# Direct transfers of the first projection split between ScalarE's and SyncE's queues

**Profile.** One profiled execution on the slowest core, in us unless ns is written; L12 is line 12 of the kernel. 1 busy time (PEld: TensorE's weight loads), 2 busy tenths in 40 slices (PEclk: granted clock), 3 DMA queues, 4 the chain that ended last, 5 costly groups with the idle time before them and its releaser, 6 DMA issues. The chain is left out here.

```text
span 641.2 us, 11843 instructions; the slowest of 8 cores (627.8 to 641.2 us)
## 1 busy us (share of the span) xinstructions
PE 552.1 (86%) x4330; PEld 332.9 (52%) x4330; DVE 424.6 (66%) x1602; ACT 299.0 (47%) x532; POOL 160.4 (25%) x239
## 2 busy tenths in 40 slices
PE   3799649999999999999999997789982488999697
PEld 2467324444555555555555554567551266666475
DVE  4575849999788789787667631553641869872652
ACT  1344114555666666666776664233340043445242
POOL 2345211101202412212213667223450000000233
PEclk9799859999999999999999998789995679999899
DMA  8479969970180000000000000000469571000001
GB/s 233 100 172 142 107 124 173 189 183 11 39 231 2 3 1 3 1 1 2 2 2 3 3 3 1 1 1 0 52 115 149 138 191 39 4 2 4 1 17 65
DMA packets 36347, 40.23 MB, mean 63 GB/s; under 512 B 11182, under 2 KB 30110, under 8 KB 36162
## 3 DMA queue, kind: packets, MB, share of 16 engines
q1 hardware_dynamic: 35138, 39.31, 30.4%
q0 software_dynamic: 1152, 0.17, 0.2%
HBM read 26.91 MB, written 9.12 MB: 56 GB/s over the span
## 5 line engine op out<-in xcount | busy, mean ns | idle before, releaser
L933 ACT ACTIVATE full_probs<-full_pS 116x696 f32<-116x696 f32 (+4 forms) x320 | 186.0, 628 | 123.2 <-PE full_pS L861 103.4
L947 DVE TENSOR_REDUCE full_maxes<-full_pM 116x1 f32<-116x444 f32 (+7 forms) x261 | 145.4, 592 | 26.8 <-PE full_pM L823 25.1
L823 PE MATMUL full_pM<-full_k_local,full_q_local 117*116 117x401 bf16 (+10 forms) x352 | 118.2, 348 | 2.3 <-DVE full_maxes L956 1.4
L877 PE MATMUL full_pO<-full_probs,v_far 116*32 116x348 f32 (+4 forms) x1280 | 107.7, 408 | 0.2
L861 PE MATMUL full_pS<-full_q_local,full_k_local 120*116 120x348 bf16 (+4 forms) x512 | 104.3, 282 | 3.0 <-ACT full_probs L933 2.6
L956 DVE CUSTOM_DVE_ANT_0 masked<-full_pM,mask_wide 116x380 bf16<-116x380 f32 (+9 forms) x160 | 83.3, 528 | 28.5 <-issue 27.0
L823 PEld LDWEIGHTS full_pM<-full_k_local,full_q_local 117*116 117x116 bf16 x352 | 43.7, 129 | 66.4 <-DVE full_maxes L947 36.0
L861 PEld LDWEIGHTS full_pS<-full_q_local,full_k_local 120*116 120x116 bf16 (+1 forms) x512 | 63.3, 131 | 22.6 <-ACT full_probs L933 12.1
L1343 DVE CUSTOM_DVE_ANT_0 band_masked<-band_pM,mask_q 128x256 bf16<-128x256 f32 (+1 forms) x138 | 48.8, 404 | 14.4 <-issue 13.4
L1332 ACT ACTIVATE band_probs<-band_pS 128x1024 f32<-128x1024 f32 (+2 forms) x40 | 37.5, 941 | 43.4 <-PE band_pS L1268 43.1
L1227 PE MATMUL band_pM<-band_k_op,band_q_op 96*128 96x256 bf16 (+1 forms) x138 | 28.2, 301 | 18.3 <-DMA band_k_op<-k_parts 17.7
(11 more groups left out here) (200 smaller groups left out, 830.6 us busy)
## 6 DMA issues: line engine op xcount, KB each, us to landing
band_q_op<-q_parts SPq DMA_DIRECT2D x18, 145.0 KB, 3.3
band_k_op<-k_parts SPq DMA_DIRECT2D x18, 145.0 KB, 3.3
full_k_local<-k_parts SPq DMA_DIRECT2D x12, 200.5 KB
full_k_local<-k_parts SPq DMA_DIRECT2D x6, 401.0 KB
proj_a_xt<-in_L_attn_a_x SPq DMA_DIRECT2D x4, 512.0 KB, 10.7
full_q_local<-q_parts SPq DMA_DIRECT2D x24, 72.5 KB
full_q_local<-q_parts SPq DMA_DIRECT2D x12, 145.0 KB
q_parts<-proj_b_parts SPq DMA_DIRECT2D x4, 348.0 KB, 7.2
```

The source lines that it names most:

```text
L823: pe.matmul(bank[0:QW, 0:p.width], queries(s, h, p.tile * QW, QW, rows), keys(h, p.key, p.width, rows), start=True, stop=True).then_inc(ri ...
L877: mm = pe.matmul(pO[VW * h:VW * (h + 1), unit.lo:unit.width], v_sb[0:rows, unit.tile, g * HG + h], probs[0:rows, u % 2, h, unit.lo:unit.wi ...
L933: act.activation(probs[0:rows, u % 2, 2 * pair:2 * pair + 2, unit.lo:unit.width], pS[0:rows, pair, :, unit.lo:unit.width], ACT.Exp).then_i ...
L947: dve.reduce_max(out, bank[0:QW, 0:p.width], AX.X).then_inc(ring_read, 1)
```

**Starting point.**

| | before |
|---|---|
| time, median of 3 runs | 646.26 us (641.98 to 648.47) |
| time of the profiled execution | 643.04 us |
| its span, slowest of 8 cores | 641.2 us |
| PE busy | 552.1 us (86%) |
| DVE busy | 424.6 us (66%) |
| ACT busy | 299.0 us (47%) |
| POOL busy | 160.4 us (25%) |

**Computes.**

```python
def _L0_attn_a_ref(x, Wq, Wk, Wv, Wo):
    q = (x @ Wq.T).reshape(Bv, Tv, H, D).transpose(0, 2, 1, 3)     # H = 16 heads of D = 16
    k = (x @ Wk.T).reshape(Bv, Tv, H, D).transpose(0, 2, 1, 3)
    v = (x @ Wv.T).reshape(Bv, Tv, H, D).transpose(0, 2, 1, 3)
    scores = jnp.einsum('bhqd,bhkd->bhqk', q, k) / scale
    scores = scores + bias[None]                                   # distance times slope, causal
    out = jnp.einsum('bhqk,bhkd->bhqd', jax.nn.softmax(scores, axis=-1), v)
    ...
    return out @ Wo.T

x = x + _L0_attn_a_ref(_layernorm(x), ...)   # full causal attention
x = x + _L0_ffn_ref(_layernorm(x), ...)      # token mix
x = x + _L0_attn_b_ref(_layernorm(x), ...)   # attention in a band of 64
x = x + _L0_ffn_ref(_layernorm(x), ...)
```

**Change tried.** In the first three chunks of the first projection, the three transfers of an item that read its high part are issued by ScalarE's queue, right behind the instruction that writes that part; ScalarE first waits for that instruction to be done. SyncE issues the other three, as before once the low part is written. Count, size, source and target of the transfers are the same.

```diff
@@ sync(sp, loads_after)
                 if goes_direct(it):
                     part_of, dst = operand(it)
-                    for s in range(NPRODUCTS):
+                    for s in (s for s in range(NPRODUCTS) if part_of[s] > 0):
                         sp.dma_start(dst[product_rows(s)], parts[it.n % slots][:, part_of[s], 0:size(ch)]
                                      ).then_inc(parts_stored[it.n % slots], 16)
@@ scalar(act), high(it)
             op.then_inc(high_done, 1)
+            if goes_direct(it):
+                part_of, dst = operand(it)
+                act.wait_ge(high_done, it.n + 1)
+                for s in (s for s in range(NPRODUCTS) if part_of[s] == 0):
+                    act.dma_start(dst[product_rows(s)], parts[it.n % slots][:, 0, 0:cols]
+                                  ).then_inc(parts_stored[it.n % slots], 16)
```

**Predicted.** Bound: TensorE's chain in the first projection, fed by ScalarE's copies. Nothing gained from SyncE, TensorE 3.4 to 4.5 us late and the end moved as much: 650.0 us, likely 645.5 to 655 us.

**Effect.** The kernel now needs 0.71% more time.

| | before | after |
|---|---|---|
| median of 20 runs each | 643.01 us | 648.17 us |
| ratio, 95% interval | | 1.0071 (1.0050 to 1.0091) |
| time of the profiled execution | 643.04 us | 648.8 us |
| its span | 641.2 us (core 3) | 647.0 us (core 4) |
| PE / DVE / ACT busy | 552.1 / 424.6 / 299.0 us | 554.0 / 425.0 / 299.0 us |

The account below looks back on a forecast made before the run.

Parts of the forecast that it names:

- SyncE's issues are off the path: Projection: removing 18 issues from SyncE is worth nothing; last issued at 46.1 us, first reader near 68 us.
- The forecast of the delay, chunk by chunk: ScalarE's copies in the projection: chunk 0's issues delay one 2.2 us, chunk 1's 2.9 us; chunk 2's add 4.2 us.
- The term that was mis-sized: End of the first projection: TensorE leaves it 3.4 to 4.5 us late.
- The lower bound: TensorE's projection delay of 3.4 us: copy 2.9 us late, then about half a microsecond beyond TensorE's own lateness.
- Everything behind is serial: After the projection: the kernel's end moves by as much as TensorE is late, 3.4 to 4.5 us.
- The absolute number: Whole kernel's time after the change: 650.0 us, likely between 645.5 and 655 us.
- The way to the other side: Store of first maxima escapes the big loads: losing all 7.33 us of wait against 3.5 us delay gives 642.5 us; doubted.

**Why the prediction was right, and where a step of it was off.**

**The cause.** The change made the kernel slower because ScalarE issues 18 transfers, 11.1 to 12.4 us of its time on a core, ahead of the copies to `xnT` (the transposed rows) that TensorE waits for. From TensorE's first products of the projection to its first scores of the attention it takes 4.7 us longer (60.9 against 56.2 us, means of the cores), and the kernel 4.6 us longer (ratio 1.0071, 1.0050 to 1.0091). With the same 18 issues on the same queue but behind the copies, the ratio to the kernel before on the same chip is 0.9988 (0.9969 to 1.0007) and the projection's delay 0.3 us. With no transfer moved, but ScalarE held for 13.1 us by useless copies, it is 1.0085 (1.0052 to 1.0119). The changed kernel itself was not timed in the set of these two, where the kernel before took 649.57 us; with one added wait, which held SyncE for only 0.3 to 1.9 us, it gave 1.0023 there (0.9977 to 1.0069), too wide an interval to add to this.

**SyncE's issues are off the path: right.** The prediction gave nothing for taking 18 issues from SyncE. The run with the issues behind the copies takes the same 18 away and is not measurably faster (0.9988, 0.9969 to 1.0007). The Trainium skill, page "Perfetto Trace Analysis", section DMA Optimizations, says that spreading transfers over several issuing engines may help when generating descriptors is the bottleneck. SyncE's timeline did look full (36 issues from 18.46 to 46.11 us, with a few others between them), but the last of these transfers was issued some 22 us before its first reader at 68.7 us, so it was not the bottleneck here.

**The forecast of the delay, chunk by chunk.** Chunks are counted from 0, and the measured figures are from the slowest core of each execution, shifted to the same start. The prediction let each issue of queries cost 0.63 us on ScalarE: 3.8 us a chunk, against measured 3.8 and 4.0 us. It had chunk 0's issues delay the next copy by 2.2 us (measured 2.4) and the following copy end 2.9 us late (measured 2.9). For the keys it took 4.2 us and measured was 4.7, so that copy came 6.0 us late and not the 5.5 of the forecast.

**The term that was mis-sized** is the last one, TensorE's lateness at the end of the projection: 3.4 to 4.5 us forecast, 4.7 us measured. The lower bound was 2.9 us at chunk 2's products and half a microsecond more at chunk 3's; measured in the mean of the cores were 3.3 and 4.0 us. The rest came behind that. The prediction followed only the copies, and there is a second way from ScalarE to TensorE: middle part, then GpSimd's low part, then the `rstd` of the next chunk but one, then VectorE's normalisation. The late middle part of chunk 2 left GpSimd idle for 8.32 us (4.71 us before), TensorE waited 0.36 us at 42.73 us for VectorE, as it did on all eight cores and on none before, and its transposes of chunk 4 began 4.6 us late in the mean. With the issues behind the copies two of eight cores still wait there, 1.02 and 0.47 us; on the first of them it is the high parts, late behind 6.49 us of issues, that hold VectorE.

**The clock was not in the prediction.** TensorE's longer waits went with a longer stretch at 1.2 GHz: 9.8 us after the change against 5.5 us before, means of the cores between 15 and 45 us, and 5.5 us with the issues behind the copies. The products of chunk 1 took 1.83 us on every core before and 2.4 to 3.5 us after. How much of the 4.7 us this adds was not separated.

**Everything behind is serial: about right.** The prediction let the end move by as much as TensorE was late. The kernel became 4.6 us longer (3.2 to 5.9) with the projection 4.7 us late, and 5.5 us longer (3.4 to 7.7) where the useless copies made it 6.5 us late, with a wait of only 1.2 us for the first maxima.

**The absolute number** of 650.0 us stood on a median of three runs, 646.26 us; over twenty it is 643.01 us. The forecast step of 3.7 us is to be held against 4.6 us. That 650.0 us lies only 1.8 us above the measured 648.17 us is partly luck: the start was 3.3 us too high, and the step about 0.9 us too small.

**The way to the other side did not come.** It had the transfers drain early enough for the store of the first maxima (VectorE's maxima of the first scores, which TensorE waits for) to escape SyncE's big loads of the local operands. The loads begin at 84.8 us after the change and at 84.3 us before (means of the cores), while the maxima are ready some 4 us later; so the loads are now ahead of that store on all eight cores, and TensorE's mean wait for it grew from 4.0 to 7.3 us. The prediction doubted this way because the loads would start earlier. They did not; the store came later, so the doubt was right for another reason.

**What the longer wait costs** is open within bounds. In the kernel before, four cores waited 5.1 to 7.7 us and four 0.6 to 1.7 us. Counted from their first products, the former reached the first scores 1.0 us and the end of the attention 3.0 us later than the latter, so that the long wait may cost a core some 2 us there (an estimate from one execution). The time is that of the slowest core, and in the profiled executions this one waited 7.33 us before and 7.46 us after. The attention ends 1.7 us later than the projection's shift of 4.3 us explains. But the kernel in which SyncE issued every transfer and sent the high parts early ended it 1.8 us later than the kernel before, without taking longer as a whole, so one execution does not carry a difference of that size.

**What to carry to other kernels.**

An issue of a transfer takes its time from the engine's own stream even where the profile's busy time stays the same; before moving issues to a compute engine, find what stands behind them in that stream and who waits for it. Moving issues off an engine pays only if that engine's transfers are waited for. If the issues must be there, put them behind the last instruction of the stretch that another engine needs: the same 18 issues cost 4.6 us in one place and nothing measurable in the other. And when a wait is added to test an order, read from the trace how long it held: here it held 0.3 to 1.9 us, and most of what changed had another reason.

**What the runs showed of the hardware.**

- An issue cost ScalarE's sequencer about what it cost SyncE's: a median of 0.62 us for the queries' and 0.64 us for the keys' on core 4 after, against 0.58 us for SyncE's on core 3 before. Single ones took far longer. With the issues behind the copies, one that began at some 27.4 us on core 1, right behind SyncE's issues of the constants (24.25 to 26.7 us), took 3.6 us; that the constants were the reason is not shown. The view of that line (min/median/max in ns):

```profile
L385 ACTq DMA_DIRECT2D q_extra<-proj_a_parts x12: 575/610/3597, 18.5 to 31.0; - x12
```

- A second queue did not make the transfers finish sooner: the loads, which wait for all of the projection's stores, began at 84.8 against 84.3 us. The Trainium skill, page "DMA: Bandwidth & Descriptors", section Issuing engines are not separate DMA queues, says that transfers of all issuing engines run on the same 16 DMA engines and interleave. The two starts fit that, but which engines carried which queue no run here shows.
- Whether the small store of the first maxima meets the big loads goes with 6 us of one wait, and differs between the cores of one execution. Before the change, GpSimd began to issue the store at 81.5 to 84.2 us. On the four cores whose loads began 3.4 us or more behind that, TensorE waited 0.6 to 1.7 us; on the four where they began at most 1.1 us behind it or ahead of it, 5.1 to 7.7 us. Core 0 began its loads at 86.37 us, where core 3 began them at 83.04 us and waited 7.33 us. TensorE's timeline on core 0 before:

```profile
86.54 0.64 PE L861 MATMUL full_pS<-q_extra,k_extra 120*111 120x232 bf16 x2 [0.64 <-DMA q_extra<-full_max_parts]
```

  About half of such a gain is given back later: core 0 began these scores 6.3 us ahead of core 3 and reached the end of the attention only 2.6 us ahead (393.33 against 395.96 us), or, counted from their first products, 7.4 and 3.7 us ahead.
